# Layer 2's head stage: parts made straight from the bank, late stores on another queue, whole-array spare products

## The chip, the cores and the metric

One core of a Trainium2 chip runs the whole program. The metric is the device time of one execution in microseconds. The kernel before was timed at 1929.06 us, the median of three runs between 1922.54 and 1933.42.

## The reference

Four transformer-like layers follow one another on 2 x 1024 tokens of width 256. The change touches Layer 2's attention alone, with 16 heads of 16 columns:

```python
qkv = (h @ Wqkv.T + bqkv).reshape(B, N, num_heads, hd, 3)
q, k, v = (jnp.moveaxis(qkv[..., i], 2, 1) for i in range(3))
energy = jnp.einsum('bhqd,bhkd->bhqk', q, k)
att = jax.nn.softmax(energy, axis=-1) / D ** 0.5
out = jnp.einsum('bhqk,bhkd->bhqd', att, v)
```

All of it is float32. Where the fast form of a float32 product is used, each operand is split into a high part and a low part (the rest), and three products are added.

## The kernel before, in words

`layer2_qkv` (from L1897) makes Q, K and V of four chunks of 512 tokens. For each chunk and each of four blocks n (two of Q, two of K) TensorE adds up a bank; ScalarE copies it with its bias to `full` (L1974, `act.activation(full...)`, counted by `fulls`); VectorE rounds `full` to the high part `hi` (L2036) and subtracts to get the low part `lo` (L2038); SyncE stores both to memory (`store`, L1920 on, eight transfers of 256 KB for a chunk). TensorE takes a bank again when `fulls` says that ScalarE has copied it. Then come V's products (L2018) and VectorE's V sums with the bias (L2042), four for a chunk. `hi` and `lo` have two buffers, so the third and fourth chunk wait for the stores of the first and second.

The head stage works on pairs of heads (`NarrowPairs`, from L1642), 16 pairs; pairs 0 to 7 belong to the first two chunks, the first batch. A pair's Q and K come back from memory in eight loads (`load_pair`). SyncE's order at the end of the projection: stores of chunks 0 and 1, a wait for both, the loads of pair 0, the stores of chunk 2, a wait for pair 0; then the block closes for all engines. In the head stage it goes on: loads of pair 1, the stores of chunk 3, a wait for all stores, a load of Layer 3's weights, and then turn by turn the loads of pair m + 3, the stores of results, and `place_shift`, which puts the row maxima of a pair, turned, as two more rows into Q (eight small transfers, L1714).

For each pair and each of eight token tiles t, TensorE first makes the scores as rows (`row`, L1756: four products of 48 rows by 512 columns, two for each head, head 0 in one half of the array and head 1 in the other), VectorE takes their maxima (L1824), and after eight tiles these are split, turned (L1831 to L1836) and placed. Then TensorE makes the scores again, transposed and with the maximum subtracted (`score`, L1772), ScalarE takes the exponents (L1874), and `mix` (L1786) multiplies with V in four columns of the array. Rows run twelve tiles ahead of the scores: eight of pair 0 and four of pair 1 form the run-in, 12 steps with no score in them. In a run-in step a spare product stands behind each of the four row products (`ahead_of_scores`, L1763): the other head's row product once more, 48 rows in the other half of the array, into a score bank that is overwritten later.

`w3hi` is a large buffer that during Layer 2 holds high parts of the projection's weights and tokens; Layer 3's weights come into it later in the head stage.

Of the kernel before, what the change touches and what calls it, by code (L numbers as in the profile page):

```python
# [13 lines left out]
F32 = mybir.dt.float32  # L14
BF16 = mybir.dt.bfloat16
F32R = mybir.dt.float32r
# [6 lines left out]
P = 128  # L23
# [1617 lines left out]
class NarrowPairs:  # L1641
# [10 lines left out]
    def __init__(self, s, parts, V, out, ident, hd, vscale, tiles, pending, later):  # L1652
        self.V, (self.out, self.sums), self.hd, self.vscale = V, out, hd, vscale
        self.mw = 32
        (self.K, self.Q), self.pending = tiles, pending
        self.Q = self.Q + [s.sb("Q3", [P, S], F32R)]
        self.vs = s.sb("vs", [P, self.SLOTS, 2, TB, self.mw])
        self.pT = s.sb("pT", [P, 4, 2, S])
        self.osb = s.sb("osb", [P, 2, C])
        self.nm = s.sb("nm", [P, 2, 2 * TB])  # L1660
        self.parts_nm = s.sb("nm_parts", [P, 4 * TB], F32R)
        self.shift = s.sb("shift", [P, 4 * TB])
        self.rowb = [s.ps(f"rowb{i}", (P, S)) for i in range(2)]
        self.score = [s.ps(f"score{i}") for i in range(3)]
        self.ob = s.ps("out")
        self.loaded = [s.sem(f"loaded{i}") for i in range(self.SLOTS)]
        self.stored = [s.sem(f"stored{i}") for i in range(2)]
        (self.constants, self.staged, self.rowsums, self.maxes, self.high, self.split, self.turned, self.shifted,
         self.scores, self.exps, self.mixed, self.ocopied) = (s.sem(n) for n in (
             "v_constants", "v_staged", "row_scores", "maxima", "maxima_hi", "maxima_lo", "maxima_turned",  # L1670
             "shift_in_stack", "scores", "exps", "mixed", "out_copied"))
        self.q, self.k = parts
        self.second_load, self.last_store, self.second_pair = later

    def need(self, eng, sem, value):
        if value > 0:
# [13 lines left out]
    def sp_program(self, sp):  # L1690
# [24 lines left out]
                                 self.shift[r:r + 2 * TB, :]).then_inc(self.shifted, 16)  # L1715

        self.second_load(sp)
        self.last_store(sp)
        for sem, value in self.pending:
            sp.wait_ge(sem, value)  # L1720
        self.side.sp_load(sp, 0)
        for m in self.TURNS:
            if m == 3:
                self.side.sp_load(sp, 1)
                self.side.sp_load_rest(sp)
            if m >= -1 and self.there(m + 3):
# [20 lines left out]
    def pe_program(self, pe):  # L1747
        def row(m, t, h, c):
            u, r = m % self.SLOTS, 64 * h
            if c == 0:  # L1750
                if t == 0:
                    self.need(pe, self.loaded[u], (m // self.SLOTS + (u >= self.EARLY)) * 16 * self.LOADS)
                    if m == 1:
                        pe.wait_ge(self.second_pair, 16 * self.LOADS)
                self.need(pe, self.maxes, (TB * m + t) * 2 + h - 1)
            mm = pe.matmul(self.rowb[h][:, c * C:(c + 1) * C], self.Q[u][r:r + self.SPLIT, t * P:(t + 1) * P],  # L1756
                           self.K[u][r:r + self.SPLIT, c * C:(c + 1) * C], start=True, stop=True)
            if c == 1:
                mm.then_inc(self.rowsums, 1)

        def ahead_of_scores(t, h, c):
            r = 64 * h
            pe.matmul(self.score[2 - 2 * h][:, :], self.Q[0][r:r + self.SPLIT, t * P:(t + 1) * P],  # L1763
                      self.K[0][r:r + self.SPLIT, c * C:(c + 1) * C], start=True, stop=True)

        def score(m, k, h, c, place):
            u, r = m % self.SLOTS, 64 * h
# [23 lines left out]
        for m in self.TURNS:  # L1791
            for k in range(TB):
                mr, tr = self.ahead(m, k)
                for phase in range(2):
                    for c in range(2):
                        if self.there(mr):
                            row(mr, tr, phase, c)
                        if self.there(m):
                            score(m, k, *self.part(mr, phase, c))
                        elif m < 0 and self.there(mr):  # L1800
                            ahead_of_scores(tr, 1 - phase, c)
                    mine, kk = (m, k - self.LAG) if k >= self.LAG else (m - 1, k - self.LAG + TB)
                    if self.there(mine) and (phase == 0 or 0 < kk < TB - 1):
                        mix(mine, kk, phase)
# [46 lines left out]
    def act_program(self, act):  # L1851
        def ocopy(m):
            act.wait_ge(self.mixed, TB * (m + 1))
            self.need(act, self.stored[m % 2], 16 * self.STORES * (m // 2))
            act.activation(self.osb[:, m % 2, :], self.ob[:, :], ACT.Copy).then_inc(self.ocopied, 1)

        for sem, value in self.pending:
            act.wait_ge(sem, value)
        for m in self.TURNS:
# [35 lines left out]
def layer2_qkv(nc, sems, g, w, norm):  # L1895
# [5 lines left out]
    with Stage(nc, sems, "l2qkv") as s:  # L1901
        X, V, wT = g["X"], g["V2"], g["w2qkvT"]
        wv_ = wT[:, :].rearrange("p (k m c) -> p k c m", k=KF, c=3)
        bc, br = g["bc2"], g["br2"]
        full = s.sb("full", [P, 2, 4, C])
        hi, lo = s.sb("hi", [P, 2, 4, C], F32R), s.sb("lo", [P, 2, 4, C], F32R)
        ones, early, second = s.sem("k_ones"), s.sem("first_pair"), s.sem("second_pair")
        bank = [s.ps(f"bank{i}") for i in range(8)]
        NW, NX = KF * 3 * D, 2 * KF * C
# [3 lines left out]
        xparts = [f[:, NW:NW + NX].rearrange("p (u k c) -> p u k c", u=2, k=KF) for f in free]  # L1913
        whs, wls = s.sem("weights_hi"), s.sem("weights_lo")
        nt = norm.attach(s, g["gain2"], g["shift2"], g["ident"], bank[0:2], xparts)
        sums, fulls, his, los, vs, vc = (s.sem(n) for n in (
            "qk_sum", "qk_full", "qk_hi", "qk_lo", "v_sum", "v_copied"))
        stored = [s.sem(f"stored{i}") for i in range(2)]

        def store(sp, c):  # L1920
            b, at = c * C // S, c * C % S
            for n in range(4):
                qk, m = divmod(n, KF)
                for part, (src, made) in enumerate(((hi, his), (lo, los))):
                    sp.wait_ge(made, c * 4 + n + 1)
                    h0 = b * H + m * (P // HD)
                    sp.dma_start(g["q2k2"][qk][h0:h0 + P // HD, part, :, at:at + C],
                                 src[:, c % 2, n, :].bitcast(F32)).then_inc(stored[c % 2], 16)

        def second_pair(sp):  # L1930
            load_pair(sp, (g["l2K"][1], g["l2Q"][1]), g["q2k2"], 1, HD, second)

        g["l2_second_load"], g["l2_last_store"] = second_pair, lambda sp: store(sp, NC - 1)
        g["l2_second_pair"] = second
        block = s.block()

        @block.sync
        def _(sp):
            for c in range(NC - 1):
                if c == NC // B:  # L1940
                    for u in range(2):
                        sp.wait_ge(stored[u], 8 * 16)
                    sp.wait_ge(ones, 2)
                    load_pair(sp, (g["l2K"][0], g["l2Q"][0]), g["q2k2"], 0, HD, early)
                store(sp, c)
            sp.wait_ge(early, 8 * 16)

        g["l2_pending"] = [(stored[u], NC // 2 * 8 * 16) for u in range(2)]

# [13 lines left out]
        def _(act):  # L1963
# [4 lines left out]
            def qk(c):  # L1968
                for n in range(4):
                    i, m = divmod(n, KF)  # L1970
                    act.wait_ge(sums, c * 4 + n + 1)
                    if n == 0 and c >= 2:
                        act.wait_ge(los, (c - 1) * 4)
                    act.activation(full[:, c % 2, n, :], bank[2 + n][:, :], ACT.Identity,  # L1974
                                   bias=bc[:, m, i:i + 1]).then_inc(fulls, 1)

            for c in range(NC):
                if c >= 1:
# [8 lines left out]
        def _(pe):  # L1987
            nt.pe_turn(pe, 0)
            for c in range(NC):
# [6 lines left out]
                for n in range(4):  # L1996
                    i, m = divmod(n, KF)
                    if c >= 1:
                        pe.wait_ge(fulls, (c - 1) * 4 + n + 1)
                    for kf in range(KF):  # L2000
                        if c == 0:
                            mm = pe.matmul(bank[2 + n][:, :], wv_[:, kf, i, m * P:(m + 1) * P],
# [22 lines left out]
        def _(dve):  # L2025
# [4 lines left out]
            def split(c):  # L2030
# [1 line left out]
                if c >= 2:  # L2032
                    dve.wait_ge(stored[c % 2], 8 * 16)
                for n in range(4):
                    dve.wait_ge(fulls, c * 4 + n + 1)
                    dve.tensor_copy(hi[:, c % 2, n, :], full[:, c % 2, n, :]).then_inc(his, 1)  # L2036
                    dve.wait_ge(his, c * 4 + n + 1)
                    dve.tensor_tensor(lo[:, c % 2, n, :], full[:, c % 2, n, :], hi[:, c % 2, n, :].bitcast(F32),  # L2038
                                      ALU.subtract).then_inc(los, 1)
                for t in range(TC):  # L2040
                    dve.wait_ge(vs, c * 2 + t // 2 + 1)
                    dve.tensor_tensor(V[:, b * H:(b + 1) * H, (c * TC + t) % TB, :],  # L2042
# [1136 lines left out]
def build(nc, d, out):  # L3179
# [9 lines left out]
    with ExitStack() as always:  # L3189
# [24 lines left out]
        with ExitStack() as layer2:  # L3214
# [25 lines left out]
            with ExitStack() as weights3:  # L3240
# [3 lines left out]
                with Semaphores(nc) as sems:  # L3244
                    with ExitStack() as qkv3:
                        sb(qkv3, "w3hi", [P, KF * 3 * H * 64], F32R)
                        sb(qkv3, "w3lo", [P, KF * 3 * H * 64], F32R)
                        with ExitStack() as c:
                            sb(c, "V2", [P, B * H, TB, D // H])
                            sb(c, "n4", [P, TC * D + 22 * T])  # L3250
                            with ExitStack() as pairs:
                                for n in ("l2K0", "l2K1", "l2Q0", "l2Q1"):
# [6 lines left out]
                                tokens = TokensL2(sems, g, first, norm4)  # L3259
                                heads_stage(nc, sems, g, "l2h", NarrowPairs, g["q2k2"], g["V2"], o2, D // H, D ** -0.5,  # L3260
                                            lambda s: CentredWeights(s, g, w[3]), (g["l2K"], g["l2Q"]), g["l2_pending"], first, tokens,
                                            ((g["l2_second_load"], g["l2_last_store"], g["l2_second_pair"]),))
# [31 lines left out]
```

## Time and profile before

| | |
|---|---|
| profiled execution | 1928.67 us |
| its span, first to last instruction | 1927.0 us |
| mean granted TensorE clock | 0.942 |
| busy: TensorE, VectorE, ScalarE, GpSimd | 1762.6, 1453.8, 1152.4, 757.8 us |
| Layer 2's projection | about 460 to 511.6 us |
| Layer 2's head stage | 512.3 to about 880 us |

How to read it: the profile comes from one execution, and all times in it are microseconds from the span's start. A busy TensorE is not one at its peak, since products overlap and their ends are modelled. The granted clock is a share of 2.4 GHz; it shows two levels, 0.50 (1.2 GHz) and 1.00. A number in brackets behind a row is the idle time of the engine before it, with what ended it. SPq is SyncE's queue; its rows are the issues of transfers, not the transfers.

### The profile page before, as it was taken

What the parts mean: (1) busy time and instruction counts of PE and PEld (TensorE: products, weight loads), DVE (VectorE), ACT (ScalarE), POOL (GpSimd) and SP (SyncE); (2) the same over time, 40 slices, a digit from 0 to 9 for tenths busy, and PEclk for the clock granted to TensorE, in tenths of its full rate; (3) what the DMA queues carried; (4) which work ended last, traced back from release to release, by engine and by line L of the source; (5) the groups of instructions that cost most, each with busy time, mean ns of one, the idle gap of its engine ahead of it and who ended that gap; (6) DMA issues with size and microseconds to landing.
All of it is one profiled execution on the core that took longest, in us unless ns stands there. A gap on an engine that the chain in (4) does not pass through costs nothing. (4 is left out here: it accounts for less than half of the span.)

```text
span 1927.0 us, 37473 instructions
## 1 busy us (share of the span) xinstructions
PE 1762.6 (91%) x14461; PEld 1169.1 (61%) x14461; DVE 1453.8 (75%) x2486; ACT 1152.4 (60%) x2061; POOL 757.8 (39%) x674
## 2 busy tenths in 40 slices
PE   7998999898799999998989699999999999893697
PEld 5766689697533333345767455566666666492597
DVE  5666745755789999987888688888888888566795
ACT  3332333423148888875667577777777777533485
POOL 3456620364231402001565545555444554305143
PEclk8999999999769999998999799999999999996699
DMA  5000000201533121212669855455456565126363
GB/s 162 1 1 28 1 14 1 66 1 33 174 86 99 48 53 41 64 33 72 202 203 271 248 121 126 101 123 129 107 125 146 144 146 130 34 88 187 108 196 59
DMA packets 196195, 191.29 MB, mean 99 GB/s; under 512 B 64497, under 2 KB 154353, under 8 KB 195761
## 3 DMA queue, kind: packets, MB, share of 16 engines
q1 hardware_dynamic: 192944, 184.69, 35.7%
q0 software_dynamic: 3072, 4.20, 1.3%
q8 instruction: 115, 1.88, 0.4%
q14 instruction: 64, 0.52, 0.1%
HBM read 121.20 MB, written 67.37 MB: 98 GB/s over the span
## 5 line engine op out<-in xcount | busy, mean ns | idle before, releaser
L1624 POOL TENSOR_SCALAR l3h_prob<-l3h_prob,l3h_inv 128x1024 f32<-128x1024 f32 x256 | 283.4, 1119 | 288.0 <-DVE l3h_inv L1584 288.0
L1824 DVE TENSOR_REDUCE l2h_nm<-l2h_rowb 128x1 f32<-128x1024 f32 x256 | 302.7, 1218 | 28.5 <-PE l2h_rowb L1756 28.0
L1577 DVE TENSOR_REDUCE l3h_nmax<-l3h_score 128x1 f32<-128x1024 f32 x256 | 309.4, 1214 | 14.6 <-PE l3h_score L1514 10.2
L1874 ACT ACTIVATE l2h_pT<-l2h_score 128x512 f32<-128x512 f32 x512 | 273.8, 598 | 48.5 <-PE l2h_score L1772 29.1
L1607 ACT ACTIVATE l3h_prob<-l3h_score,l3h_nmax 128x1024 f32<-128x1024 f32 x256 | 282.2, 1112 | 3.6 <-DVE l3h_nmax L1577 3.4
L1569 DVE COPY l3h_pT<-l3h_ring 128x512 f32<-128x512 f32 x256 | 175.8, 687 | 96.5 <-PE l3h_ring L1527 96.5
L1539 PE MATMUL l3h_out<-l3h_pT,l3h_vs 128*64 128x512 f32 x1024 | 247.3, 605 | 0.8 <-ACT l3h_osb L1600 0.8
L1571 ACT ACTIVATE l3h_pT<-l3h_ring 128x512 f32<-128x512 f32 x256 | 154.1, 602 | 141.7 <-PE l3h_ring L1527 141.7
L1527 PEld LDWEIGHTS l3h_ring<-ident,l3h_prob 64*128 64x128 f32 x4096 | 159.7, 138 | 126.7 <-POOL l3h_prob L1624 111.0
L1527 PE MATMUL l3h_ring<-ident,l3h_prob 64*128 64x64 f32 x4096 | 177.0, 226 | 8.9 <-POOL l3h_prob L1624 6.4
L1786 PE MATMUL l2h_out<-l2h_pT,l2h_vs 128*32 128x256 f32 (+1 forms) x1792 | 158.8, 428 | 0.0
L2701 POOL TENSOR_TENSOR l3qkv_lo<-l3qkv_full,l3qkv_hi 128x1024 fp32r<-128x1024 f32 x32 | 97.8, 3059 | 95.3 <-ACT l3qkv_hi L2598 95.3
L1514 PE MATMUL l3h_score<-k3first,q3first 64*128 64x512 f32 x768 | 109.7, 417 | 7.8 <-PEq L69 6.1
L1756 PE MATMUL l2h_rowb<-l2K,l2Q 48*128 48x512 f32 x256 | 103.9, 502 | 12.6 <-PEq L69 8.8
L1539 PEld LDWEIGHTS l3h_out<-l3h_pT,l3h_vs 128*64 128x64 f32 x1024 | 62.8, 136 | 84.3 <-issue 76.0
L1514 PE MATMUL l3h_score<-l3h_K,l3h_Q 64*128 64x512 f32 x768 | 106.3, 406 | 0.5
L1772 PE MATMUL l2h_score<-l2Q,l2K 50*128 50x512 f32 x256 | 97.2, 465 | 2.7 <-DMA l2Q<-l2h_shift 1.4
L1299 POOL TENSOR_TENSOR l1mlp_y_lo<-l1mlp_y,l1mlp_y_hi 128x512 fp32r<-128x512 f32 x32 | 44.4, 1411 | 126.1 <-DVE l1mlp_y_hi L1411 126.1
L1756 PEld LDWEIGHTS l2h_rowb<-l2K,l2Q 48*128 48x128 f32 x256 | 45.5, 216 | 73.3 <-DVE l2h_nm L1824 57.0
L1514 PEld LDWEIGHTS l3h_score<-k3first,q3first 64*128 64x128 f32 x768 | 70.4, 193 | 20.9 <-issue 6.2
L1786 PEld LDWEIGHTS l2h_out<-l2h_pT,l2h_vs 128*32 128x32 f32 x1792 | 35.8, 108 | 76.3 <-issue 45.1
L1514 PEld LDWEIGHTS l3h_score<-l3h_K,l3h_Q 64*128 64x128 f32 x768 | 67.9, 186 | 13.0 <-ACT l3h_prob L1607 1.8
(483 smaller groups left out, 4215.1 us busy)
## 6 DMA issues: line engine op xcount, KB each, us to landing
q3first<-l_q SPq DMA_DIRECT2D x64, 256.0 KB, 4.4
l3h_Q<-l_q SPq DMA_DIRECT2D x64, 256.0 KB, 4.3
l_q<-l3qkv_hi SPq DMA_DIRECT2D x16, 512.0 KB, 5.0
l_q<-l3qkv_lo SPq DMA_DIRECT2D x16, 512.0 KB, 4.4
l_k<-l3qkv_hi SPq DMA_DIRECT2D x16, 512.0 KB, 4.5
l_k<-l3qkv_lo SPq DMA_DIRECT2D x16, 512.0 KB, 3.3
k3first<-l_k SPq DMA_DIRECT2D x64, 128.0 KB, 4.5
l3h_vs<-l_v SPq DMA_DIRECT2D x32, 256.0 KB, 2.9
```

What stands on the lines that cost most here:

```text
L1514: mm = pe.matmul(self.score[t % 2][:, c * C:(c + 1) * C], self.Q[u][r, x, t * P:(t + 1) * P], self.K[u][r, y, :], start=i == 0, stop=i == 2)
L1527: mm = pe.transpose(self.turn_bank(g, half)[:, kk * P // 2:(kk + 1) * P // 2], self.prob[r, g % 4, kk * P:(kk + 1) * P], self.ident[r, r])
L1539: mm = pe.matmul(self.ob[c * self.hd:(c + 1) * self.hd, :], self.vs[:, n % 2, kk, :], self.pT[:, n % 2, kk, c * C:(c + 1) * C], start=kk = ...
L1569: eng.tensor_copy(dst, src).then_inc(self.emptied_d, 1)
L1571: eng.activation(dst, src, ACT.Copy).then_inc(self.emptied_a, 1)
L1577: dve.tensor_reduce(self.nmax[:, g % 4:g % 4 + 1], self.score[g % 2][:, :], AX.X, ALU.max, negate=True).then_inc(self.maxes, 1)
L1607: act.activation(self.prob[:, q, :], self.score[g % 2][:, :], ACT.Exp, bias=self.nmax[:, q:q + 1], accum_out=self.total[:, q:q + 1]).then_ ...
L1624: pool.tensor_scalar(self.prob[:, q, :], self.prob[:, q, :], self.inv[:, q:q + 1], self.vscale, ALU.mult, ALU.mult).then_inc(self.scaled, 1)
L1756: mm = pe.matmul(self.rowb[h][:, c * C:(c + 1) * C], self.Q[u][r:r + self.SPLIT, t * P:(t + 1) * P], self.K[u][r:r + self.SPLIT, c * C:(c ...
L1786: mm = pe.matmul(self.ob[r:r + self.mw, at:at + w], self.vs[:, m % self.SLOTS, h, k, :], self.pT[:, g % 4, h, c * C + at:c * C + at + w], ...
L1824: dve.tensor_reduce(self.nm[:, mr % 2, at:at + 1], self.rowb[h][:, :], AX.X, ALU.max, negate=True).then_inc(self.maxes, 1)
L1874: act.activation(self.pT[:, g % 4, h, c * C:(c + 1) * C], self.score[v % 3][:, :], ACT.Exp).then_inc(self.exps, 1)
```

## The change

Three edits. (1) ScalarE writes the high part straight from the bank; VectorE makes the low part as (bank + bias) - high in one operation; a bank is free when the low part is made. (2) The stores of chunks 2 and 3 are issued by ScalarE at the start of the head stage, ahead of its own wait for all stores; SyncE ends the projection with the loads of pair 0 and no longer waits for them (TensorE does, before the first row), and SyncE's wait for all stores moves from ahead of the turns to turn 0, behind the first `place_shift`. (3) The spare product is one of 128 rows by 128 columns with 512 columns streamed, from `w3hi`.

```diff
-        self.second_load(sp)
-        self.last_store(sp)
-        for sem, value in self.pending:
-            sp.wait_ge(sem, value)
-        self.side.sp_load(sp, 0)
+        self.second_load(sp)
         for m in self.TURNS:
+            if m == 0:
+                for sem, value in self.pending:
+                    sp.wait_ge(sem, value)
+                self.side.sp_load(sp, 0)
...
-                    if m == 1:
-                        pe.wait_ge(self.second_pair, 16 * self.LOADS)
+                    if m < self.EARLY:
+                        pe.wait_ge((self.first_pair, self.second_pair)[m], 16 * self.LOADS)
...
-        def ahead_of_scores(t, h, c):
-            r = 64 * h
-            pe.matmul(self.score[2 - 2 * h][:, :], self.Q[0][r:r + self.SPLIT, t * P:(t + 1) * P],
-                      self.K[0][r:r + self.SPLIT, c * C:(c + 1) * C], start=True, stop=True)
+        def ahead_of_scores(h):
+            w = self.side.g["w3hi"]
+            pe.matmul(self.score[2 - 2 * h][:, :], w[:, 0:P], w[:, P:P + C], start=True, stop=True)
...
+        self.last_stores(act)
...
+        def last_stores(act):
+            for c in range(NC - 2, NC):
+                store(act, c)
...
-            for c in range(NC - 1):
-                if c == NC // B:
-                    for u in range(2):
-                        sp.wait_ge(stored[u], 8 * 16)
-                    sp.wait_ge(ones, 2)
-                    load_pair(sp, (g["l2K"][0], g["l2Q"][0]), g["q2k2"], 0, HD, early)
-                store(sp, c)
-            sp.wait_ge(early, 8 * 16)
+            for c in range(NC // B):
+                store(sp, c)
+            for u in range(2):
+                sp.wait_ge(stored[u], 8 * 16)
+            sp.wait_ge(ones, 2)
+            load_pair(sp, (g["l2K"][0], g["l2Q"][0]), g["q2k2"], 0, HD, early)
...
                     if n == 0 and c >= 2:
                         act.wait_ge(los, (c - 1) * 4)
-                    act.activation(full[:, c % 2, n, :], bank[2 + n][:, :], ACT.Identity,
-                                   bias=bc[:, m, i:i + 1]).then_inc(fulls, 1)
+                        act.wait_ge(stored[c % 2], 8 * 16)
+                    act.activation(hi[:, c % 2, n, :], bank[2 + n][:, :], ACT.Identity,
+                                   bias=bc[:, m, i:i + 1]).then_inc(his, 1)
...
-                        pe.wait_ge(fulls, (c - 1) * 4 + n + 1)
+                        pe.wait_ge(los, (c - 1) * 4 + n + 1)
...
-                    dve.wait_ge(fulls, c * 4 + n + 1)
-                    dve.tensor_copy(hi[:, c % 2, n, :], full[:, c % 2, n, :]).then_inc(his, 1)
                     dve.wait_ge(his, c * 4 + n + 1)
-                    dve.tensor_tensor(lo[:, c % 2, n, :], full[:, c % 2, n, :], hi[:, c % 2, n, :].bitcast(F32),
-                                      ALU.subtract).then_inc(los, 1)
+                    dve.scalar_tensor_tensor(lo[:, c % 2, n, :], bank[2 + n][:, :], bc[:, m, i:i + 1],
+                                             hi[:, c % 2, n, :].bitcast(F32), ALU.add, ALU.subtract).then_inc(los, 1)
```

## Rows read from the trace of the kernel before

**Rows 1.** Busy time by stage: start:end, length, each engine, granted clock, DMA.
```profile
503.60:512.30 8.70, 0.00 (x0) 0.00 (x0) 1.92 (x5) 0.00 (x0) 0.00 (x1) 0.62 0.57 175
512.30:545.20 32.90, 28.77 (x97) 12.64 (x97) 28.73 (x27) 0.00 (x0) 3.80 (x12) 0.50 0.67 194
545.20:563.70 18.50, 17.50 (x79) 7.72 (x79) 12.25 (x13) 11.75 (x21) 3.12 (x2) 0.50 0.09 24
563.70:604.30 40.60, 40.25 (x356) 14.82 (x352) 38.27 (x39) 35.05 (x66) 17.31 (x17) 1.00 0.25 51
```

**Rows 2.** Timeline of SyncE's queue: start, length, line, transfer, number of issues.
```profile
484.24 0.56 SPq L1927 DMA_DIRECT2D l_q<-l2qkv_hi  x1
...
499.61 0.35 SPq L1635 DMA_DIRECT2D l2Q<-l_q  x1
...
503.26 0.58 SPq L1927 DMA_DIRECT2D l_q<-l2qkv_hi  x1
...
510.25 1.30 SPq L1927 DMA_DIRECT2D l_k<-l2qkv_lo  x1
...
531.10 0.37 SPq L261 DMA_DIRECT2D l2h_centre_raw<-in_L_cond_Wqkv  x1
...
535.84 5.33 SPq L1714 DMA_DIRECT2D l2Q<-l2h_shift  x8
```

**Rows 3.** Timeline of TensorE: its last projection product, first row, first score.
```profile
503.25 0.28 PE L2018 MATMUL l2qkv_bank<-w3hi,w3lo 128*128 128x256 f32 x1
512.34 0.76 PE L1756 MATMUL l2h_rowb<-l2K,l2Q 48*128 48x512 f32 x1 [8.81 <-PEq L69]
...
545.23 0.79 PE L1772 MATMUL l2h_score<-l2Q,l2K 50*128 50x512 f32 x1 [1.36 <-DMA l2Q<-l2h_shift]
```

**Rows 4.** Timeline of VectorE at the projection's end: last low part, last V sums.
```profile
503.23 0.69 DVE L2038 TENSOR_TENSOR l2qkv_lo<-l2qkv_full,l2qkv_hi 128x512 fp32r<-128x512 f32 x1
503.84 1.68 DVE L2042 TENSOR_TENSOR V<-l2qkv_bank,carry 128x256 f32<-128x256 f32 x4
```

**Rows 5.** Timeline of ScalarE: the second chunk's first two values (merged).
```profile
479.94 1.28 ACT L1974 ACTIVATE l2qkv_full<-l2qkv_bank,carry 128x512 f32<-128x512 f32 x2
```

**Rows 6.** Line 1824 in the run-in: ns shortest/median/longest, first and last start.
```profile
L1824 DVE TENSOR_REDUCE l2h_nm<-l2h_rowb x24: 1181/1216/1225, 513.6 to 542.9; 128x1 f32<-128x1024 f32 x24
```

**Rows 7.** Timeline of VectorE: third and fourth turn of a pair's maxima.
```profile
582.68 0.21 DVE L1836 STREAM_TRANSPOSE l2h_shift<-l2h_nm_parts 128x32 f32<-128x32 f32 x1
...
602.99 0.21 DVE L1836 STREAM_TRANSPOSE l2h_shift<-l2h_nm_parts 128x32 f32<-128x32 f32 x1
```

**Rows 8.** Timeline at Layer 1's block change: GpSimd's last, TensorE's first operation.
```profile
240.77 2.86 POOL L1112 TENSOR_TENSOR l_vp_lo<-l1qkv_v,l_vp_hi 128x256 fp32r<-128x256 f32 x4 [1.16 <-DVE l_vp_hi L1092]
...
243.98 0.77 PE L1184 MATMUL l1att_score<-l_kp_hi,l_qp_hi 128*128 128x512 f32 x1 [4.28 <-PEq L69]
```

**Rows 9.** Timeline of TensorE: row and mix at clock 0.50, then at 1.00.
```profile
559.43 0.79 PE L1756 MATMUL l2h_rowb<-q3first,k3first 48*128 48x512 f32 x1
...
560.58 0.65 PE L1786 MATMUL l2h_out<-l2h_pT,l2h_vs 128*32 128x256 f32 x4
...
603.26 0.39 PE L1756 MATMUL l2h_rowb<-l2K,l2Q 48*128 48x512 f32 x1
...
603.59 0.41 PE L1786 MATMUL l2h_out<-l2h_pT,l2h_vs 128*32 128x256 f32 x2
```

**Rows 10.** Line 2006 alone: start:end, length, products, weight loads, clock, DMA.
```profile
478.00:482.00 4.00, 4.00 (x19) 3.27 (x18) 1.00 0.51 185
```

**Rows 11.** Busy time around two earlier pauses of TensorE, columns as in rows 1.
```profile
114.30:116.20 1.90, 0.09 (x1) 0.02 (x1) 1.67 (x6) 0.00 (x0) 1.28 (x2) 1.00 0.01 4
117.50:119.00 1.50, 1.50 (x5) 1.13 (x4) 0.59 (x1) 0.00 (x0) 1.46 (x1) 0.50 0.00 0
352.80:354.40 1.60, 0.05 (x2) 0.06 (x2) 1.44 (x4) 1.43 (x3) 0.00 (x0) 1.00 0.74 236
354.40:358.00 3.60, 2.76 (x16) 2.22 (x17) 3.57 (x13) 1.15 (x2) 0.00 (x0) 1.00 1.02 327
```

More of the change, by code:

```diff
@@ L1672, in __init__ @@
         self.q, self.k = parts
-        self.second_load, self.last_store, self.second_pair = later
+        self.second_load, self.last_stores, self.first_pair, self.second_pair = later
     def need(self, eng, sem, value):
@@ L1800, in pe_program @@
                         elif m < 0 and self.there(mr):
-                            ahead_of_scores(tr, 1 - phase, c)
+                            ahead_of_scores(1 - phase)
                     mine, kk = (m, k - self.LAG) if k >= self.LAG else (m - 1, k - self.LAG + TB)
@@ L1904, in layer2_qkv @@
         bc, br = g["bc2"], g["br2"]
-        full = s.sb("full", [P, 2, 4, C])
-        hi, lo = s.sb("hi", [P, 2, 4, C], F32R), s.sb("lo", [P, 2, 4, C], F32R)
         ones, early, second = s.sem("k_ones"), s.sem("first_pair"), s.sem("second_pair")
@@ L1915, in layer2_qkv, with store @@
         nt = norm.attach(s, g["gain2"], g["shift2"], g["ident"], bank[0:2], xparts)
-        sums, fulls, his, los, vs, vc = (s.sem(n) for n in (
-            "qk_sum", "qk_full", "qk_hi", "qk_lo", "v_sum", "v_copied"))
+        hi, lo = s.sb("hi", [P, 2, 4, C], F32R), s.sb("lo", [P, 2, 4, C], F32R)
+        sums, his, los, vs, vc = (s.sem(n) for n in ("qk_sum", "qk_hi", "qk_lo", "v_sum", "v_copied"))
         stored = [s.sem(f"stored{i}") for i in range(2)]
-        def store(sp, c):
+        def store(eng, c):
             b, at = c * C // S, c * C % S
@@ L1924, in store @@
                 for part, (src, made) in enumerate(((hi, his), (lo, los))):
-                    sp.wait_ge(made, c * 4 + n + 1)
+                    eng.wait_ge(made, c * 4 + n + 1)
                     h0 = b * H + m * (P // HD)
-                    sp.dma_start(g["q2k2"][qk][h0:h0 + P // HD, part, :, at:at + C],
+                    eng.dma_start(g["q2k2"][qk][h0:h0 + P // HD, part, :, at:at + C],
                                  src[:, c % 2, n, :].bitcast(F32)).then_inc(stored[c % 2], 16)
@@ L1931, in second_pair @@
             load_pair(sp, (g["l2K"][1], g["l2Q"][1]), g["q2k2"], 1, HD, second)
-        g["l2_second_load"], g["l2_last_store"] = second_pair, lambda sp: store(sp, NC - 1)
-        g["l2_second_pair"] = second
+        def last_stores(act):
+            for c in range(NC - 2, NC):
+                store(act, c)
+        g["l2_second_load"], g["l2_last_stores"] = second_pair, last_stores
+        g["l2_first_pair"], g["l2_second_pair"] = early, second
         block = s.block()
@@ L2034, in split @@
                 for n in range(4):
-                    dve.wait_ge(fulls, c * 4 + n + 1)
-                    dve.tensor_copy(hi[:, c % 2, n, :], full[:, c % 2, n, :]).then_inc(his, 1)
+                    i, m = divmod(n, KF)
                     dve.wait_ge(his, c * 4 + n + 1)
-                    dve.tensor_tensor(lo[:, c % 2, n, :], full[:, c % 2, n, :], hi[:, c % 2, n, :].bitcast(F32),
-                                      ALU.subtract).then_inc(los, 1)
+                    dve.scalar_tensor_tensor(lo[:, c % 2, n, :], bank[2 + n][:, :], bc[:, m, i:i + 1],
+                                             hi[:, c % 2, n, :].bitcast(F32), ALU.add, ALU.subtract).then_inc(los, 1)
                 for t in range(TC):
@@ L3261, in build @@
                                             lambda s: CentredWeights(s, g, w[3]), (g["l2K"], g["l2Q"]), g["l2_pending"], first, tokens,
-                                            ((g["l2_second_load"], g["l2_last_store"], g["l2_second_pair"]),))
+                                            ((g["l2_second_load"], g["l2_last_stores"], g["l2_first_pair"], g["l2_second_pair"]),))
                             layer3_qkv(nc, sems, g, w[3], first, tokens, norm4)
```

## The prediction

> **What bounds the kernel now.** I read the time by stage first [rows 1]. Between Layer 2's projection and the point where its head stage runs evenly, each engine is short of work: 8.7 us with no product at all on TensorE, then 32.9 us of row products alone (the run-in: no head has its row maxima yet) and 18.5 us with the first head pair, all at a granted clock of 0.50, that is 1.2 GHz. From 563.7 us on the clock is 1.00 (2.4 GHz) and VectorE is busy 38.27 of 40.60 us. Everything before that point is latency, not throughput, and the change works there.
>
> Then I read SyncE's own queue, for what the 8.7 us wait for [rows 2]. The second chunk's stores start at 484.24; SyncE waits for them until 499.61, issues the eight loads of the first head pair, then from 503.26 the eight stores of the third chunk, the last ending at 510.25 + 1.30 = 511.55. Only then can the block close: TensorE, done at 503.25 + 0.28 = 503.53, starts the rows at 512.34 [rows 3]. VectorE's last V sums end at 503.84 + 1.68 = 505.52 [rows 4], so the closing is SyncE's alone.
>
> Last, the run-in and what follows it. The 24 maxima, 1.22 us each, run from 513.6 to 542.9 [rows 6]; TensorE then lacks the shift rows and starts the first score at 545.23 [rows 3]. The third turn of the maxima starts at 582.68, the fourth at 602.99 [rows 7]: 20.31 us for 8 steps, 2.54 us a step, is the even pace.
>
> **The change, part by part.**
>
> *Parts from the bank.* VectorE loses 16 casts and its 16 subtractions read the bank. An operation of that kind and size took 0.69 us [rows 4]; with a bank as operand I allow 0.6 to 1.1 and take 0.69. The last one then follows ScalarE's last value by 0.7 us, near 502.1, before TensorE's last product, so none of it is on the path. TensorE now gets a bank back from VectorE instead of ScalarE, some 0.7 us later; a chunk's products last 9 us, so this hides. ScalarE's value is now the high part itself, and the second chunk's first one exists at 479.94 + 0.64 = 480.6 [rows 5] instead of the store's 484.24: the stores may start up to 3.6 us sooner. ScalarE's new wait before the fourth chunk (stores of the second landed) has four bank values queued behind it and VectorE's low parts behind those; even if nothing lands before 499.6, four at 0.7 us are out by 502.4.
>
> *End of the projection.* SyncE now ends with the first pair's loads: stores landed between 499.6 - 3.6 = 496.0 and 499.6, plus 3.65 us of issue [rows 2]. What is late next is VectorE: two of its four V sums (0.42 us each) need TensorE's last product, 503.53 + 0.84 = 504.4. From the last instruction to the next block's first product took 0.35 us where GpSimd closed a block (240.77 + 2.86 = 243.63, product at 243.98) [rows 8]. So the rows start at 504.8 instead of 512.34, **7.6 us earlier**. They now wait for the first pair themselves: issued by 499.7 to 503.3, it must land within 1.5 to 5 us. Had it landed as late as the block's closing allows, this gain shrinks to nothing; I take it as there in time, since 3.6 us of the store's head start stand behind it.
>
> *Late stores on ScalarE's queue.* 16 stores leave SyncE; ScalarE has no computing in that stretch (busy 0.00 in the run-in [rows 1]). SyncE can load pairs 1 and 2 at once, and the shift rows no longer stand behind the stores' landing (531.10) and a load [rows 2]. ScalarE's exponents do stand behind it: 27.8 us from the third chunk's first store to that landing, now counted from 504.8, give 532.6, and the extra pair beside it up to 4 us more at the run-in's 194 GB/s: 533 to 537.
>
> The Trainium skill has a rule here, "DMA: Bandwidth & Descriptors", "Issuing engines are not separate DMA queues": another issuing engine saves only the issue time, and the transfers share the same engines. The trace has all of them on one queue and cannot show it; by the rule the landing stays at 533 to 537 and does not come sooner, which is what I count.
>
> *Spare products.* Each of the 12 run-in steps has four row products and four spares. Before, row and spare sat in the two halves of the array and started together; a whole-array spare excludes the row. So 96 products come one after another. No row shows such a change of shape at each product. The nearest are row to mix at the two levels: 603.26 to 603.59, 0.33 us at clock 1.00; 559.43 to 560.58 for two, 0.575 us at 0.50 [rows 9]. Whole-array products in a run are the other end: 19 in 4.00 us, 0.21 us [rows 10]. At clock 1.00 the run-in is 96 x 0.33 = 31.7 us, or, from the other end, VectorE's 24 x 1.22 = 29.3. I take 31.7, the row with a change of shape. Rows then end at 504.8 + 31.7 = 536.5. The shift path: the first pair's 64 products, 21.1 us, then the last maximum and its turn, about 1.8 us, give 527.7; eight issues 5.33 us [rows 2]; and as long as from 541.17 to 545.23 for the landing, 4.1 us: 537.1. The first score at 537.1 is **8.1 us earlier**.
>
> The skill's "TensorEngine Tiling (Array Packing)", "Key Properties", says that a change of tiling mode drains TensorE. The rows agree: 0.33 against 0.21 us. Without that rule, at 0.21 us, the run-in would be VectorE's 29.3 us and the sum some 2 us better.
>
> *What the clock gives back.* From first score to third turn took 582.68 - 545.23 = 37.45 us; 12 steps at 2.54 are 30.5. Of the other 7.0, about 3.4 stay (table load, first maximum, turn). If the clock stands at 1.00 from the start, **3.6 us** go; the bounds are 0 and 7.0.
>
> **Sum.** 8.1 + 3.6 = 11.7 us. VectorE carries the even part of the stage afterwards, so it reaches the end. The profiled execution took 1928.67 us (span 1927.0 and 1.7 around it), the median of the runs 1929.06: 1917.0 us.
>
> **The rivals.** *The clock falls in the hand-over and stays low.* TensorE would pause 504.8 - 503.5 = 1.3 us. After a pause of 1.55 us the clock stayed at 1.00, after one of 1.81 it was 0.50 soon after [rows 11]; 1.3 is the safer side, but a pair that lands 0.5 us late may be enough. At 0.50 the run-in is 96 x 0.56 to 0.575 = 54 to 55 us and VectorE waits in every step. Nothing in the old run-in raised the clock in 32.9 us. For a rise speaks that with the mixes among the rows it did rise, against it that this took 18.5 us [rows 1]. First score at 504.8 + 54 = 558.8 or later, 13.6 to 15 us after the old one, nothing given back: 1943 us. [...]
>
> *The spares are dear at the full clock too.* If a change of shape costs twice what it did between rows and mix, 0.43 us a product instead of 0.33, the run-in is 41 us, the first score at 546.1, and of the clock's 3.6 us 2.7 stay: 1926 us. For it speaks that a whole-array spare leaves no half of the array free to be loaded meanwhile; against it that nothing between the products waits for another engine.
>
> *A landing takes the wait over.* First pair at 507, or ScalarE's stores 4 us after the first score could start: 4 us less, 1921 us. The 5 us between my bounds for either landing speak for it, the earlier start of the stores against it. That the spares do nothing for the clock though it survives the pause is in these prices already.
>
> **How the numbers follow.** Forecast 0.62, low clock 0.23, dear spares 0.08, late landing 0.07. The forecast's own range is 1910 to 1924. For 8 in 10 the range must reach past the two middle cases and the near edge of the low clock (a clock that comes back half way, 1930 to 1940): 1910 to 1940. Half a per cent, 9.6 us, is what a measurement tells from no change. Of the forecast some 0.72 lies beyond it, 0.45, and a little of the late landing: faster 0.47. The rest of the forecast, the dear spares and most of the late landing: same 0.30. Low clock: slower 0.23.
>
> **What would show it.** Right: the rows' first product near 504.8; SyncE's last issue in the projection a load of the first pair; granted clock 1.00 from there to the even stage; run-in products 0.3 to 0.35 us apart; first score near 537; fourth turn of the maxima near 591. Wrong: a clock of 0.50 in the run-in with products 0.56 us apart; TensorE waiting for the first pair; ScalarE's first exponent later than the first score by more than the table load.

## The result, and the profile after

The changed kernel took 1947.25 us (median of 4 runs, 1945.91 to 1948.48) against 1925.8 us for the kernel before (now 4 runs): a ratio of 1.011, 95% interval 1.0074 to 1.0145. A later series gave 1.0121 (1.0088 to 1.0153). It is some 1.1% slower; 1917.0 us was forecast. The profiled execution has a span of 1946.8 us.

First the timelines at the hand-over, of TensorE with its first score behind, then VectorE, then SyncE's queue (start, length, engine, line, operation; in brackets the idle time before and what ended it).

```profile
502.77 0.28 PE L2019 MATMUL l2qkv_bank<-w3hi,w3lo 128*128 128x256 f32 x1
504.30 0.47 PE L1756 MATMUL l2h_rowb<-l2K,l2Q 48*128 48x512 f32 x1 [1.25 <-PEq L69]
504.70 0.50 PE L1763 MATMUL l2h_score<-w3hi 128*128 128x512 f32 x1
505.12 0.50 PE L1756 MATMUL l2h_rowb<-l2K,l2Q 48*128 48x512 f32 x1
505.55 0.50 PE L1763 MATMUL l2h_score<-w3hi 128*128 128x512 f32 x1
...
508.11 0.50 PE L1763 MATMUL l2h_score<-w3hi 128*128 128x512 f32 x1
508.54 0.74 PE L1756 MATMUL l2h_rowb<-l2K,l2Q 48*128 48x512 f32 x1
509.21 0.79 PE L1763 MATMUL l2h_score<-w3hi 128*128 128x512 f32 x1
509.93 0.79 PE L1756 MATMUL l2h_rowb<-l2K,l2Q 48*128 48x512 f32 x1
...
570.69 0.79 PE L1771 MATMUL l2h_score<-l2Q,l2K 50*128 50x512 f32 x1
```
```profile
500.94 0.75 DVE L2038 SCALAR_TENSOR_TENSOR l2qkv_lo<-l2qkv_bank,carry,l2qkv_hi 128x512 fp32r<-128x512 f32 x1 [0.61 <-ACT l2qkv_hi L1975]
503.09 0.89 DVE L2042 TENSOR_TENSOR V<-l2qkv_bank,carry 128x256 f32<-128x256 f32 x2 [0.51 <-PE l2qkv_bank L2019]
...
512.21 1.23 DVE L1823 TENSOR_REDUCE l2h_nm<-l2h_rowb 128x1 f32<-128x1024 f32 x1 [1.67 <-PE l2h_rowb L1756]
...
604.85 0.21 DVE L1835 STREAM_TRANSPOSE l2h_shift<-l2h_nm_parts 128x32 f32<-128x32 f32 x1
```
```profile
480.23 0.57 SPq L1925 DMA_DIRECT2D l_q<-l2qkv_hi  x1
...
494.89 0.36 SPq L1635 DMA_DIRECT2D l2Q<-l_q  x1
...
498.08 0.42 SPq L1638 DMA_DIRECT2D l2K<-l_k  x1
```

They answer to [rows 2 to 4, 7]. From the start of the last projection product to the first row it is 504.30 - 502.77 = 1.53 us; it was 9.09. From there row and spare come strictly one after another: 0.40 to 0.44 us apart up to 508.54, 0.427 in the mean of nine, and 0.72 us apart from 509.21 on. This interval from one product's start to the next is called the pitch below. VectorE, which had set the pace, now waits 1.67 us before each maximum at the lower clock, and the first score starts at 570.69 instead of 545.23.

The stages (columns as in rows 1: length, then busy time of PE, PEld, DVE, ACT and POOL, granted clock, DMA share, GB/s):

```profile
503.50:508.60 5.10, 4.30 (x11) 1.91 (x11) 2.93 (x4) 0.00 (x0) 3.81 (x12) 1.00 0.47 128
508.60:570.70 62.10, 62.10 (x89) 24.49 (x88) 26.90 (x25) 0.00 (x0) 0.00 (x0) 0.50 0.37 121
570.70:580.20 9.50, 8.52 (x33) 4.52 (x34) 6.53 (x6) 6.41 (x11) 0.00 (x0) 0.50 0.00 0
580.20:620.00 39.80, 39.35 (x352) 14.59 (x348) 37.87 (x38) 34.87 (x66) 20.47 (x18) 1.00 0.24 50
```

The clock comes through the pause at 1.00 and falls to 0.50 (from 2.4 to 1.2 GHz) inside the run-in, at 508.6, with TensorE shown busy without a gap since the first row. It stays low for all of the 62.1 us.

Against [rows 3] and [rows 7] (the third turn of the maxima started at 582.68, now at 604.85), the difference of the two spans, 19.8 us, is made up so: hand-over 1.53 - 9.09 = -7.6; run-in at full clock 96 x 0.427 = 41.0 instead of 545.23 - 512.34 = 32.9, +8.1; the fall of the clock, 66.4 - 41.0 = +25.4; first score to third turn 34.2 instead of 37.45, -3.3; what lies before the last projection product -0.5, behind the third turn -2.4. Sum 19.7.

### The profile page after: what moved, and what is told of

Read it like the earlier page. It is cut to its first block and busy times, and to the rows that moved or that the text cites. A ratio compares the mean times of both kernels' runs of the same rounds, so it can differ in the third digit from the quotient of the medians.

```text
span 1946.8 us, 37457 instructions
## 1 busy us (share of the span) xinstructions
PE 1793.0 (92%) x14461; PEld 1178.5 (61%) x14461; DVE 1440.4 (74%) x2470; ACT 1152.9 (59%) x2061; POOL 759.8 (39%) x674
## 3 DMA queue, kind: packets, MB, share of 16 engines
q1 hardware_dynamic: 190768, 180.50, 34.7%
## 5 line engine op out<-in xcount | busy, mean ns | idle before, releaser
L1756 PE MATMUL l2h_rowb<-l2K,l2Q 48*128 48x512 f32 x256 | 110.9, 508 | 2.4 <-PEq L69 1.2
```

## The experiments

Executions enter this stage at different times (the last projection product started at 493.45 to 503.50 us), so places are counted from the start of that product: the first row, the first score, and the third turn of a pair's maxima. "Low" is the time at 0.50 where the clock was still 1.00 at the first score. All profiles, in us:

| profile | first row | first score | clock back at 1.00, from first score | third turn | span |
|---|---|---|---|---|---|
| before | 9.1 | 42.0 | 18.5 | 79.4 | 1927.0 |
| before, again (e12) | 8.2 | 41.6 | 29.1 | 83.5 | 1923.6 |
| changed | 1.5 | 67.9 | 9.6 | 102.1 | 1946.8 |
| changed, again (e11) | 1.5 | 68.0 | 9.5 | 102.1 | 1946.1 |
| e1, old spares | 1.5 | 32.3 | 38.3 | 78.3 | 1921.4 |
| e10, the same again | 1.5 | 31.5 | 35.8 | 76.4 | 1926.8 |
| e2, new spares alone | 10.1 | 79.5 | 18.6 | 117.0 | 1961.8 |
| e3, same half | 1.5 | 35.8 | 24.8 | 75.9 | 1923.5 |
| e4, grouped | 1.5 | 33.2 | 10.2 (low 6.8 of it) | 66.8 | 1916.5 |
| e9, the same again | 1.5 | 33.2 | 30.7 (low 27.3) | 75.5 | 1924.0 |
| e5, whole-array rows | 1.5 | 30.5 | 9.5 (low 6.8) | 64.4 | 1905.8 |
| e6, no spares | 1.5 | 31.5 | 35.8 | 76.4 | 1923.6 |
| e7, late stores alone | 1.7 | 31.7 | 18.5 | 69.1 | 1915.1 |
| e8, one spare | 1.5 | 43.2 | 10.5 | 77.6 | 1922.8 |

From the third turn to the end of the span it is 1340.6 to 1347.5 us in all of them: what the change does is over by then. Between the first score and the third turn the profiles differ with the return of the clock, whatever the kernel: 37.4 us where it came after about 18.5 us (before, e2, e7), 44.9 after 35.8 (e6, e10), 34.1 to 34.3 after 9.5 to 10.5 (the changed kernel twice, e8).

In eight profiles of the earlier hand-over the clock falls inside the run-in, each time 4.2 to 4.4 us after the first row (at 508.62 in the changed kernel, 506.17 in e6): with the alternating spares, with the old ones (e1, e10, e7), in the same half (e3), with one spare a phase (e8) and with none (e6). It holds through the run-in in e4, e9 and e5 alone. So the alternating spares didn't bring the clock down; they failed to hold it.

**e1_old_spares**, the changed kernel with the spares of before (the old definition of `ahead_of_scores` and this call); and the same again, **e10_old_spares_again**, in five rounds:

```diff
-                            ahead_of_scores(1 - phase)
+                            ahead_of_scores(tr, 1 - phase, c)
```


> The changed kernel with the old spare products (48 rows in the other half of the array); parts from the bank and late stores stay as changed. Theory T (the whole loss lies in the pitch of half-tile rows alternating with whole-array spares): first row at 504.3, run-in as long as before (32.9 us) or shorter, first score 534 to 538, some 8 us earlier than before, 1915 to 1919 us. Rival U (the earlier start is swallowed later in the stage, by ScalarE's stores or by VectorE): first score near 537 but the third turn of the maxima where it was (582.7), 1924 to 1928 us.

> The changed kernel with the old spares once more. Theory T (the 8 to 12 us won up to the first score are real and steady, what is lost behind it is the granted clock, whose return differs from execution to execution): first score within 1.5 us of 533.5, clock back anywhere from 552 to 572, third turn 33.4 us or more behind the first score and the later the later the clock; ratio 0.995 to 1.000. Rival (something of the change itself, such as ScalarE's stores, holds up the stage behind the first score): clock back by 560 and the third turn still at 579 or later.

Measured 0.9993 (0.9975 to 1.0011) and 1.0004 (0.9983 to 1.0025). The hand-over is as in the changed kernel, and the run-in is 30.8 us: the first score comes 9.7 us sooner after the projection than in before. The loss is the spares'. But the time doesn't improve. The stages of e1:

```profile
502.75:507.00 4.25, 2.67 (x16) 1.34 (x16) 3.52 (x4) 0.00 (x0) 3.76 (x12) 1.00 0.55 148
507.00:533.50 26.50, 24.31 (x81) 10.38 (x81) 24.81 (x24) 0.00 (x0) 0.00 (x0) 0.50 0.54 196
533.50:571.00 37.50, 36.53 (x184) 14.12 (x187) 23.16 (x23) 21.26 (x39) 15.95 (x12) 0.50 0.33 85
```

The clock stayed at 0.50 for 38.3 us behind the first score (18.5 in before), and the gain of 9.7 us had shrunk to 1.1 at the third turn. The time forecast (1915 to 1919) was missed for that. Rival U's times come nearer: 1922.6 and 1926.2 us for its 1924 to 1928. But ScalarE's stores hold nothing up, since its first exponent starts 2.2 us behind the first score, as in before. In e1, then in before:

```profile
535.72 4.04 ACT L1875 ACTIVATE l2h_pT<-l2h_score 128x512 f32<-128x512 f32 x8
```
```profile
547.42 4.04 ACT L1874 ACTIVATE l2h_pT<-l2h_score 128x512 f32<-128x512 f32 x8
```

e10 met what was expected of it (first score at 534.39, clock back at 570.1), save for a ratio just above its 1.000; its rival, a clock back by 560, is out.

**e2_spares_alone**, before with the new spares and nothing else (their definition and this call):

```diff
-            pe.matmul(self.score[2 - 2 * h][:, :], self.Q[0][r:r + self.SPLIT, t * P:(t + 1) * P], ...
+            pe.matmul(self.score[2 - 2 * h][:, :], w[:, 0:P], w[:, P:P + C], start=True, stop=True)
```


> The kernel before with the new whole-array spares alone. Theory T: rows start at 512.3 after a pause of 8.8 us, the clock is 0.50 from the start or soon after, 96 products of 0.72 us are 69 us: first score 580 to 583, some 36 us later than before, and 3 us of it given back: 1955 to 1962 us. Rival V (the loss comes from the spares together with the earlier start, for example ScalarE's stores beside the run-in): pitch below 0.6 us, first score before 570, under 1945 us.

Measured 1.0192 (1.0169 to 1.0215), 1961.12 us.

```profile
502.00:510.60 8.60, 0.02 (x1) 0.05 (x1) 1.10 (x3) 0.00 (x0) 0.06 (x1) 0.56 0.51 168
510.60:580.00 69.40, 69.40 (x98) 27.42 (x98) 29.36 (x27) 0.00 (x0) 3.75 (x12) 0.50 0.34 97
```

The run-in of 69.4 us is 96 x 0.723, all at 0.50. The spares alone cost more than the whole change; the earlier hand-over gives a part back. Rival V, with a pitch below 0.6 us, is out.

**e3_same_half**, each spare a 48-row product in the row's own half, so that both are serial but of one shape:

```diff
-                            ahead_of_scores(1 - phase)
+                            ahead_of_scores(tr, phase, c)
```


> The changed kernel with each spare a 48-row product in the row's own half of the array: row and spare must run one after another as in the changed kernel, but the shape never changes between a row and its spare. Theory T (the change of shape is what costs): pitch 0.21 to 0.25 us at clock 1.00, 0.43 at 0.50, run-in 30 to 41 us, first score 534 to 546, 1915 to 1927 us. Rival R (any product that shares rows of the array with the one that runs pays the same): 0.43 and 0.72 us, first score near 570, 1944 to 1950 us.

Measured 0.9985 (0.9956 to 1.0013). TensorE at full clock:

```profile
507.37 0.39 PE L1763 MATMUL l2h_score<-l2K,l2Q 48*128 48x512 f32 x1
507.60 0.39 PE L1756 MATMUL l2h_rowb<-l2K,l2Q 48*128 48x512 f32 x1
507.84 0.39 PE L1763 MATMUL l2h_score<-l2K,l2Q 48*128 48x512 f32 x1
508.17 0.49 PE L1756 MATMUL l2h_rowb<-l2K,l2Q 48*128 48x512 f32 x1
508.50 0.39 PE L1763 MATMUL l2h_score<-l2K,l2Q 48*128 48x512 f32 x1
```

Products of one half follow each other after 0.23 to 0.24 us. Around 508.17, where the half changes and the row's weight load had also waited for VectorE's maximum (0.37 us), two intervals are 0.33. To share rows of the array isn't what costs 0.43; rival R is out. The clock fell inside the run-in here too, at 509.2.

**e4_grouped** and **e9_grouped_again**, the same spares, both behind the two rows of a phase:

```diff
-                        elif m < 0 and self.there(mr):
-                            ahead_of_scores(1 - phase)
+                    if m < 0 and self.there(mr):
+                        for c in range(2):
+                            ahead_of_scores(1 - phase)
```


> The changed kernel with the same number of whole-array spares, put behind both rows of a phase instead of after each row: half as many changes of shape, same products. Theory T: a change costs some 0.2 us at clock 1.00 and 0.3 at 0.50, so a phase of two rows and two spares takes 1.2 to 1.4 us instead of 1.7 (1.00), 2.2 to 2.4 instead of 2.9 (0.50): first score 533 to 538 if the clock stays, 554 to 562 if it falls; 1916 to 1938 us. Rival R: 1.7 and 2.9 us a phase as in the changed kernel, first score near 570, 1944 to 1950 us.

> The grouped kernel once more, for its interval and a second profile. Theory T: four products of a phase in 1.32 us, first score within 1 us of 536.4, clock 1.00 through the run-in again, third turn of the maxima 569 to 571; ratio 0.993 to 0.995. Rival (the clock held by luck): a granted clock of 0.50 within the run-in, first score after 555.

Measured 0.9942 (0.9919 to 0.9964) and 0.9942 (0.9913 to 0.9971): faster than both kernels, 1914.24 and 1914.71 us. TensorE in e4 (x2 marks two products in a row), then its stages, then those of e9:

```profile
505.97 0.73 PE L1756 MATMUL l2h_rowb<-l2K,l2Q 48*128 48x512 f32 x2
506.63 0.73 PE L1763 MATMUL l2h_score<-w3hi 128*128 128x512 f32 x2
507.29 0.73 PE L1756 MATMUL l2h_rowb<-l2K,l2Q 48*128 48x512 f32 x2
```
```profile
504.70:536.40 31.70, 31.70 (x96) 14.15 (x96) 28.97 (x27) 0.00 (x0) 3.75 (x12) 1.00 0.59 203
536.40:540.00 3.60, 2.50 (x13) 1.14 (x12) 3.03 (x3) 2.98 (x5) 0.00 (x0) 0.96 0.99 347
540.00:546.30 6.30, 6.30 (x27) 3.56 (x25) 4.13 (x4) 4.30 (x10) 0.00 (x0) 0.50 0.46 77
546.30:590.00 43.70, 43.34 (x386) 15.88 (x384) 41.83 (x42) 37.98 (x73) 20.43 (x18) 1.00 0.21 48
```
```profile
505.00:536.70 31.70, 31.68 (x96) 14.19 (x96) 28.95 (x27) 0.00 (x0) 3.79 (x12) 1.00 0.58 203
...
540.00:566.50 26.50, 26.50 (x140) 9.96 (x137) 16.30 (x16) 14.77 (x29) 14.43 (x12) 0.50 0.12 21
```

Two rows and two spares take 507.29 - 505.97 = 1.32 us, where the changed kernel takes 4 x 0.427 = 1.71. The products are the same 96; two changes of shape fewer in four save 0.39 us, **0.19 us a change**. With a pitch of 1.32 / 4 = 0.33 us the run-in is 31.7 us, and both times the clock stays at 1.00 through it. It falls behind the first score, though, for 6.8 us in the one and 27.3 us in the other profile, which shifts the third turn by 8.7 us. The expected third turn was missed in e9 by that, and the expectation's rival isn't what happened either.

**e5_whole_rows**, the run-in's rows as whole-array products too, so that the kernel leaves out the first maxima:

```diff
+            if TB * m + t < 12:
+                w = self.side.g["w3hi"]
+                mm = pe.matmul(self.rowb[h][:, c * C:(c + 1) * C], w[:, 0:P], w[:, P:P + C], ...
```


> The changed kernel with the row products of the run-in's 12 steps replaced by whole-array products of the spare's kind (the maxima of the first head pair and of half the second are left out of the computation), so that no shape changes before the first score. Theory T (the change of shape costs 0.2 us): pitch 0.21 to 0.23 us, four products 0.9 us, VectorE's 1.22 us sets the pace, clock 1.00, first score 533 to 535, third turn of the maxima 568 to 570. Rival Q (the pitch is 0.33 us for every product here, as the even starts of the grouped kernel suggest): four products 1.32 us, first score 536 to 537.

```profile
503.11 0.39 PE L1767 MATMUL l2h_score<-w3hi 128*128 128x512 f32 x1
503.34 0.39 PE L1758 MATMUL l2h_rowb<-w3hi 128*128 128x512 f32 x1
503.56 0.39 PE L1767 MATMUL l2h_score<-w3hi 128*128 128x512 f32 x1
```

Without a change of shape 0.23 us, in the same places and on the same banks; rival Q is out. VectorE sets the pace, the clock is 1.00 for the 29.0 us, and the first score comes at 30.5. The kernel took 0.9919 of before (0.9893 to 0.9945).

The weight loads (PEld) show what the change of shape costs. First the changed kernel, then e5:

```profile
505.12 0.18 PEld L1756 LDWEIGHTS l2h_rowb<-l2K,l2Q 48*128 48x128 f32 x1 [0.24 <-issue]
505.55 0.19 PEld L1763 LDWEIGHTS l2h_score<-w3hi 128*128 128x128 f32 x1 [0.24 <-issue]
```
```profile
502.89 0.19 PEld L1767 LDWEIGHTS l2h_score<-w3hi 128*128 128x128 f32 x1
503.12 0.19 PEld L1758 LDWEIGHTS l2h_rowb<-w3hi 128*128 128x128 f32 x1
```

In e5 the load for the product at 503.11 starts at 502.89, 0.22 us ahead, under the product before it. In the changed kernel each load starts with its own product (505.12, 505.55). A load takes 0.18 to 0.19 us, and 0.28 to 0.29 at clock 0.50 (at 511.38 and 512.10), which is what a change adds at either level. By these rows the load is no longer hidden.

**e8_one_spare**, as e4 with one spare a phase (one call instead of the loop over c):

> The grouped kernel with one whole-array spare behind the two rows of a phase instead of two: half the spare work, the same number of changes of shape. Theory T: a phase is two changes and one product without (2 x 0.43 + 0.23 = 1.09 us), so VectorE's 1.22 us sets the pace: first score 533 to 535 if the clock holds and 1911 to 1915 us. If half the work doesn't hold the clock: 2 x 0.72 + 0.43 = 1.9 us a phase at 0.50, first score 548 to 551, 1922 to 1930 us.

```profile
504.94 0.73 PE L1756 MATMUL l2h_rowb<-l2K,l2Q 48*128 48x512 f32 x2
505.60 0.50 PE L1763 MATMUL l2h_score<-w3hi 128*128 128x512 f32 x1
506.03 0.73 PE L1756 MATMUL l2h_rowb<-l2K,l2Q 48*128 48x512 f32 x2
...
510.79 1.22 PE L1756 MATMUL l2h_rowb<-l2K,l2Q 48*128 48x512 f32 x2
...
512.66 1.22 PE L1756 MATMUL l2h_rowb<-l2K,l2Q 48*128 48x512 f32 x2
```

506.03 - 504.94 = 1.09 us at full clock and 512.66 - 510.79 = 1.87 at half, as 2 x 0.43 + 0.23 and 2 x 0.72 + 0.43 say: the price of a change holds in a mix that it wasn't taken from. The clock fell near 507, so the second forecast holds in pitch and time: 1926.0 us, ratio 1.0001 (0.9971 to 1.0031). The first score, at 544.5 (43.2 us from the mark), came some 2 us sooner than its 548 to 551 even from the same entry, since the first 4 us ran at full clock.

**e6_no_spares** (the two lines of the spare's call taken out) and **e7_late_stores_alone** (the parts again through `full`, spares of before):

```diff
-                    act.activation(hi[:, c % 2, n, :], bank[2 + n][:, :], ACT.Identity, ...).then_inc(his, 1)
+                    act.activation(full[:, c % 2, n, :], bank[2 + n][:, :], ACT.Identity, ...).then_inc(fulls, 1)
...
+                    dve.tensor_copy(hi[:, c % 2, n, :], full[:, c % 2, n, :]).then_inc(his, 1)
```


> The changed kernel without any spare products. Theory T: rows at 504.7, VectorE sets the pace (1.22 us a maximum), the clock falls within some us as with the old spares; first score 533 to 535; what is left to see is when the clock comes back: 1915 to 1925 us. Rival (the old 48-row spares held the run-in up or kept the clock low): first score before 532, or the clock back before 555 and 1912 us or less.

> The late stores on ScalarE's queue alone; parts through the full copy and spares as before. Theory T (the hand-over's gain is the queue, the parts only bring VectorE's V sums forward): VectorE ends at 505 to 505.5, rows start at 505.5 to 506, 6 to 7 us earlier than before. Rival (without the parts' head start of the stores the first pair lands too late): rows wait for a landing at 507 to 509.

Measured 0.9973 (0.9938 to 1.0008) and 0.9987 (0.9956 to 1.0016). e6: without any spares the stage goes as with the old ones (first score at 31.5, clock 0.50 from about 506 to 567): the 48-row spares did nothing that can be seen. Its first score, at 531.83 in its own trace, lies 0.2 us under the rival's bound of 532, but this execution had entered the stage 2.4 us sooner than the changed kernel's, so the rival has nothing from it. Its 1925.53 us is just above the 1915 to 1925 expected. e7: the rows start 1.67 us after the last product began, on the landing of the first pair:

```profile
503.47 0.49 PE L1756 MATMUL l2h_rowb<-l2K,l2Q 48*128 48x512 f32 x1 [1.39 <-DMA l2K<-l_k]
```

The queue alone makes 9.09 - 1.67 = 7.4 of the hand-over's 7.6 us, more than the 6 to 7 expected; the parts from the bank add 0.1, by the earlier landing. One profile doesn't stand for its kernel here: e7's took 1916.8 us with a median of 1923.8, e6's 1925.4 where four of its ten executions took 1913.7 to 1916.3.

**e11_changed_again** and **e12_before_again**, no edit:

> The changed kernel itself once more. Theory T: pitch 0.43 us at clock 1.00 and 0.72 at 0.50; the clock falls within 10 us of the first row, not in the pause before it; first score within 2 us of 570.7; ratio 1.008 to 1.013. Rival (the fall is luck, the pitch alone is steady): clock 1.00 through the run-in, first score 504.3 + 41 = 545 to 546.

> The kernel before once more, for a second profile of it. Theory T (the scatter of its times is when the clock comes back): first score within 1 us of 545.2, clock back somewhere else than at 563.8, and third turn earlier or later with it, by about half of the shift. Rival (the scatter lies elsewhere in the program): clock back within 2 us of 563.8, third turn at 582.7, and another span all the same.

e11 repeats the pitch, the fall inside the run-in (about 507, 4 us behind the first row) and the first score. It entered the stage 1.5 us earlier, so the absolute figure agrees as well, 569.2. In e12 the clock came back 29 us behind the first score instead of 18.5, and the third turn came 4.1 us later, counted from the projection. In its own trace it came back at 564.1, within the rival's 2 us, but the third turn was at 577.0, not 582.7. And the absolute first score, 535.0, was far off the expected one:

```profile
0.00:60.00 60.00, 48.89 (x215) 35.36 (x216) 38.73 (x61) 23.32 (x39) 24.04 (x22) 0.97 0.45 130
...
501.60:535.00 33.40, 28.78 (x97) 12.64 (x97) 28.74 (x27) 0.00 (x0) 3.81 (x12) 0.50 0.68 191
535.00:564.00 29.00, 28.02 (x139) 11.25 (x139) 18.10 (x18) 17.08 (x31) 13.01 (x11) 0.50 0.07 15
```

This execution had a clock of 0.97 in its first 60 us (0.89 in the first profile) and came to the stage 9.8 us sooner. The scatter of before has two places at least, the entry into this stage and the return of the clock, and neither theory had both.

## Why the prediction was wrong

- **The hand-over was right.** Forecast 7.6 us, measured 7.56; VectorE's V sums end last (503.98), the rows start 0.32 us later, the first pair is in time, its stores beginning at 480.23 (480.6 forecast). The low parts took 0.75 us for the 0.69 taken. The clock came through the pause of 1.25 us, as forecast.
- **The step that failed first is the pitch of the spares**: "At clock 1.00 the run-in is 96 x 0.33 = 31.7 us". I took the interval from a row's start to a mix's start [rows 9] as the price of a product with a change of shape. The trace of before had a sign against it. The row ahead of that one has the same shape, and the interval between them is 0.33 us as well:

```profile
602.93 0.49 PE L1756 MATMUL l2h_rowb<-l2K,l2Q 48*128 48x512 f32 x1
```

e4 shows what such an interval is: there all four starts are 0.31 to 0.34 us apart, though only two of the four are changes. Only the sum over a cycle counts, 1.32 us = 2 x 0.43 + 2 x 0.23. In the changed kernel every product is a change: 0.43, and 41.0 us for the 31.7. The rival of the dear spares had this figure to the hundredth, with 0.08 of the chance, but in part by luck: it doubled the price from the same row. Its reason, that no half of the array is free for a load, doesn't hold either, for in e5 no half is free and the loads are hidden.
- **The second step that failed is the clock in the run-in**, which the sum took as 1.00 throughout, with no row of alternating products that held it. It fell by another way than the rival said. The rival's place for it was the pause; but the pause was survived (also in e4 and e9, with one of 1.25 us), and the fall came 4.3 us behind the first row. In e4 and e9 the same products, grouped, kept the clock. Two profiles of each agree, so the order of the products decides it here. With the fall the pitch was 0.72 us, not the 0.56 to 0.575 that I had from [rows 9], the same misreading at the lower level. I had given the dear spares a full clock (1926 us). That the spares do nothing for the clock though it survives the pause was to be "in these prices already", and none of the prices has a clock that falls behind the pause, or a pitch of 0.72 us. The low clock's 1943 us comes near the measured 1947 by chance: it has a fall in the pause and the smaller pitch. The sum 41.0 + 25.4 = 66.4 us is the whole run-in, so of the 34.7 us above the forecast run-in of 31.7 the pitch made 9.3 and the fall of the clock 25.4.
- **What the clock gives back** stood in the sum at 3.6 us. In e4 it came to 3.9: 33.6 us from first score to third turn against 37.45, though the clock was low for 6.8 us of it. In e9 it did not come (42.3). The changed kernel got 3.3 us, because its clock came back after 9.6 us, and not by its spares: it was 0.50 before.
- **e4 does what was forecast for the changed kernel**: pitch 0.33 in the mean (of 0.43 and 0.23, so the figure fits by chance), run-in 31.7 us, clock 1.00 through it, first score 33.2 us behind the last product where 537.1 - 503.25 = 33.9 was forecast, 1914.2 us. So the other terms up to the first score stand. The late landing stayed out too: e4's first exponent starts at 538.30, 1.9 us behind its first score.

The Trainium skill's rule that a change of tiling mode drains TensorE ("TensorEngine Tiling (Array Packing)", "Key Properties") was cited. The measured cycles agree with it, 0.43 against 0.23 us; the 0.33 against 0.21 that the prediction read as agreement came from the wrong row. The Trainium skill's "TensorE: Matmul & The Clock Gate", "HAM oscillation — how this bites in real kernels", warns of idle gaps. Here 62.1 us shown without one stayed at 0.50, so freedom from gaps in the profile wasn't enough; the measurement differs from the rule, and decides.

Left open: when the clock comes back behind the first score (9 to 38 us, with the same products), and so why an earlier first score gained nothing measurable in e1, e6 and e7, where the run-in stayed at 0.50 after the fall. Why grouped pairs hold the clock, and alternating products or one spare a phase do not, isn't shown either.

## What to carry to other kernels

Take the price of a change of tile shape from a whole cycle whose changes you can count, not from one interval between two starts: in e4 the starts are spread evenly over the cycle. Then look at the weight loads, to see whether they start ahead of their products. Filler products that are meant to hold the clock belong in groups of one shape: alternating with the real work they cost pitch and didn't hold it here. Read the granted clock afterwards all the same, because grouping alone wasn't enough in e8. Compare stages from a local mark, because executions of one kernel enter a stage up to 10 us apart.

## What the hardware showed unexpectedly

- A 512-column product behind one of the same shape: 0.23 us at clock 1.00 (e5); behind one of another shape: 0.43. At 0.50 it is 0.43 (e3, 512.86 to 513.29) and 0.72. The difference, 0.2 and 0.29 us, is the length of a weight load that starts with its product instead of 0.22 us ahead.
- TensorE shown 100% busy (62.10 of 62.10 us) and the clock at 0.50 all the same, while the grouped order of the same products held 1.00 for 31.7 us. The rows of busy time contain the loads that aren't hidden.
- The granted clock of one kernel's first 60 us differed between executions, 0.89 and 0.97.
